# Router's steps ahead of the last tiles' features, first expert weights in four transfers

### What is the reference?

```python
x = x + gnn(layernorm(x), edge_index, edge_attr, lin_w, lin_b, conf_w, conf_b)
z = layernorm(x)
pooled = z.mean(axis=1)
h = gelu(pooled @ router_w1.T + router_b1)
route = softmax(h @ router_w2.T + router_b2)
idx_s, idx_t = argmax(route[:, :4]), argmax(route[:, 4:])
spatial_out  = spatial_experts(ln(z, norm_s), idx_s, ...)   # 8 heads, 512 features
temporal_out = temporal_experts(ln(z, norm_t), idx_t, ...)  # causal
z = z + cross_mha(spatial_out, temporal_out, ...)
z = z + mlp(ln(z, norm_mlp))
return x + z
```

### What does the change do?

Four things are done. PE computes the router's hidden product before it turns the last two tiles, and turns two blocks ahead of the router's second product and two behind it. ACT does its Gelu first, scales one block, does the Exp, and then scales the other three blocks. DVE does all of the router's steps first and then the splits of the last tiles. SP reads only the spatial number before it issues the key weights, as four transfers of 256 KB (rows of 2 KB instead of 8 KB), each with its own semaphore; the temporal number and two small biases come next, and the spill of the last two tiles after these. DVE splits the weights by quarters, and PE waits for quarter k before the products that use it. The computation is the same.

```diff
@@ -259,7 +259,7 @@
         xb_ready, var_ready, std_ready = sem("xb_ready"), sem("var_ready"), sem("std_ready")
         x0_ready, z0_ready, spilled, x0_in, x0b_ready = (
             sem(s) for s in ("x0_ready", "z0_ready", "spilled", "x0_in", "x0b_ready"))
-        keys_split = sem("keys_split")
+        keys_in, keys_split = [sem(f"keys_in{k}") for k in range(KD)], sem("keys_split")
         r_pool, r_poolc, r_hid, r_gelu, r_log, r_max, r_exp, r_idx = (
             sem(s) for s in ("r_pool", "r_poolc", "r_hid", "r_gelu", "r_log", "r_max", "r_exp", "r_idx"))
         zT_done, zT_act, zT_dve, spb_in, tmb_in = (sem(s) for s in ("zT_done", "zT_act", "zT_dve", "spb_in", "tmb_in"))
@@ -452,14 +452,15 @@
 
             sp.wait_ge(r_idx, 1)
             si = sp.value_load(chosen[0:1, 0:1], min_val=0, max_val=3)
+            ds = bass.ds
+
+            sp.wait_ge(w_taken, SPK)
+            for k in range(KD):
+                sp.dma_start(w_in[:, k, :], A["sp_w"][ds(si, 1), 1, :, k].rearrange("a p o -> p (a o)")).then_inc(keys_in[k], 16)
             ti = sp.value_load(chosen[0:1, 1:2], min_val=0, max_val=3)
-            ds = bass.ds
-
-            sp.wait_ge(r_hid, 1)
-            load(SPK, A["sp_w"][ds(si, 1), 1].rearrange("a p k o -> p (a k) o"))
-            spill(2)
             sp.dma_start(sp_b[:, :, :], A["sp_kqb"][ds(si, 1)].rearrange("a p u k -> p (a u) k")).then_inc(spb_in, 16)
             sp.dma_start(sp_ob[:, :], A["sp_ob"][ds(si, 1)].rearrange("a p k -> p (a k)")).then_inc(spb_in, 16)
+            spill(2)
             sp.dma_start(v_b[:, 0, :], A["sp_vb"][ds(si, 1), :].rearrange("a (k p) -> p (a k)", p=128), allow_slow_non_contiguous=True).then_inc(rows_in["SPV"], 16)
             sp.dma_start(tm_b[:, :, :], A["tm_kqpb"][ds(ti, 1)].rearrange("a p u k -> p (a u) k")).then_inc(tmb_in, 16)
             load(SPQ, A["sp_w"][ds(si, 1), 0].rearrange("a p k o -> p (a k) o"))
@@ -529,7 +530,7 @@
             def split(unit):
 
                 hi, lo = split_weights(unit)
-                pool.wait_ge(w_loaded, 16 * (unit + 1))
+                pool.wait_ge(w_loaded, 16 * unit)
                 link(g.tensor_scalar(w_in, w_in, WS, 1.0, ALU.mult, ALU.mult))
                 link(g.tensor_scalar(hi, w_in, 1.0, 1.0, ALU.mult, ALU.mult))
                 link(g.tensor_tensor(lo, w_in, hi, ALU.subtract))
@@ -712,15 +713,15 @@
 
                 f = FBASE[name]
                 hi, lo = split_weights(unit)
-                if unit == SPK:
-                    pe.wait_ge(keys_split, 1)
-                else:
+                if unit != SPK:
                     pe.wait_ge(w_split, unit + 1)
                 with pe.Fori(0, 2) as mm:
                     for b in range(2):
                         m = mm * 2 + b
                         pe.wait_ge(accF_read, m + (f + 1))
                         for k in range(KD):
+                            if unit == SPK:
+                                pe.wait_ge(keys_split, k + 1)
                             for i, (w, v) in enumerate(((hi, x[0]), (hi, x[1]), (lo, x[0]))):
                                 for s, e in SPLITS:
                                     last = mm_(PS[:, b * ACC + s:b * ACC + e], w[:, k, ds(m * 128, 128)], v[:, k, s:e],
@@ -780,10 +781,10 @@
                                    start=(t == 0 and k == 0), stop=(t == NT - 1), skip_group_check=True)
                 return last
 
-            def turned_tiles(i):
+            def turned_tiles(i, blocks=range(KD)):
                 s, e = BATCHES[i]
                 pe.wait_ge(z0_ready, e)
-                for m in range(KD):
+                for m in blocks:
                     if i:
                         pe.wait_ge(zT_act, KD * (i - 1) + m + 1)
                     for t in range(s, e):
@@ -802,15 +803,16 @@
             turned_tiles(1)
             summed(9)
             means(2).then_inc(r_pool, 1)
-            turned_tiles(2)
             pe.wait_ge(rw_in, 16)
             pe.wait_ge(r_poolc, 1)
             for k in range(KD):
                 last = mm_(PS[:, O_BANK:O_BANK + 1], rw1[:, k, :], pooled[:, k:k + 1], start=(k == 0), stop=(k == KD - 1))
             last.then_inc(r_hid, 1)
+            turned_tiles(2, range(2))
             pe.wait_ge(cols_in, 16 * 6)
             pe.wait_ge(r_gelu, 1)
             mm_(PS[0:1, T_BANK:T_BANK + 8], hid[:, :], rw2[:, :], start=True, stop=True).then_inc(r_log, 1)
+            turned_tiles(2, range(2, KD))
 
             def to_features(z, done_before):
 
@@ -1095,10 +1097,10 @@
                 for t in range(s, e):
                     a_(x0[:, t, :], x1[:, t, :], ACT.Identity, scale=rstd2[:, 0, t:t + 1], bias=nmr[:, t:t + 1]).then_inc(x0_ready, 1)
 
-            def first_features(i):
+            def first_features(i, blocks=range(KD)):
                 s, e = BATCHES[i]
                 at = slice(TP * s, TP * e)
-                for m in range(KD):
+                for m in blocks:
                     act.wait_ge(zT_done, KD * i + m + 1)
                     for dst, weight in ((xs32[m], 0), (xt32[m], 2)):
                         last = a_(dst[:, at], PS[:, TURN_BANKS[m]:TURN_BANKS[m] + TP * (e - s)], ACT.Identity,
@@ -1118,11 +1120,12 @@
             first_features(1)
             first_norm(2)
             a_(idle, zero_col[0:1, :], ACT.Gelu)
-            first_features(2)
             act.wait_ge(r_hid, 1)
             a_(hid[:, :], PS[:, O_BANK:O_BANK + 1], ACT.Gelu, bias=rb1[:, :]).then_inc(r_gelu, 1)
+            first_features(2, range(1))
             act.wait_ge(r_max, 1)
             a_(rt[0:1, 1, :], rt[0:1, 0, :], ACT.Exp, bias=rt[0:1, 2, 0:1], accum_out=rt[0:1, 2, 1:2]).then_inc(r_exp, 1)
+            first_features(2, range(1, KD))
 
             act.sem_inc(accF_read, 2)
 
@@ -1517,14 +1520,10 @@
 
             dve.wait_ge(r_pool, 1)
             v.tensor_scalar(pooled[:, :], PS[:, T_BANK:T_BANK + KD], 1.0 / N, None, ALU.mult).then_inc(r_poolc, 1)
-            split_turned(2, 0)
-            split_turned(2, 1)
             dve.wait_ge(cols_in, 16 * 6)
             dve.wait_ge(r_log, 1)
             link(v.tensor_tensor(rt[0:1, 0, :], PS[0:1, T_BANK:T_BANK + 8], rb2[:, :], ALU.add))
             v.tensor_reduce(rt[0:1, 2, 0:1], rt[0:1, 0, :], AX.X, ALU.max, negate=True).then_inc(r_max, 1)
-            split_turned(2, 2)
-            split_turned(2, 3)
             dve.wait_ge(r_exp, 1)
             link(v.reciprocal(rt[0:1, 2, 2:3], rt[0:1, 2, 1:2]))
             link(v.tensor_scalar(rt[0:1, 1, :], rt[0:1, 1, :], rt[0:1, 2, 2:3], None, ALU.mult))
@@ -1535,11 +1534,18 @@
             link(v.tensor_reduce(rt[0:1, 5, 0:2], rt[0:1, 4, :].rearrange("p (a b) -> p a b", a=2), AX.X, ALU.max))
             v.tensor_scalar(chosen[:, :], rt[0:1, 5, 0:2], -1.0, 4.0, ALU.mult, ALU.add).then_inc(r_idx, 1)
 
-            dve.wait_ge(w_loaded, 16 * (SPK + 1))
-            link(v.tensor_scalar(WH[SPK % SLOTS], w_in, WS, None, ALU.mult))
-            link(v.scalar_tensor_tensor(WL[SPK % SLOTS], w_in, WS, WH[SPK % SLOTS], ALU.mult, ALU.subtract))
+            def first_weights(k):
+                dve.wait_ge(keys_in[k], 16)
+                link(v.tensor_scalar(WH[SPK % SLOTS][:, k, :], w_in[:, k, :], WS, None, ALU.mult))
+                v.scalar_tensor_tensor(WL[SPK % SLOTS][:, k, :], w_in[:, k, :], WS, WH[SPK % SLOTS][:, k, :], ALU.mult,
+                                       ALU.subtract).then_inc(keys_split, 1)
+
+            for m in range(KD):
+                split_turned(2, m)
+            for k in range(KD):
+                first_weights(k)
+            dve.wait_ge(keys_split, KD)
             dve.sem_inc(w_taken, 1)
-            dve.sem_inc(keys_split, 1)
 
             dve.wait_ge(spb_in, 32)
             dve.wait_ge(tmb_in, 16)
```

### What does the profiler show before the change?

How to read it: one execution, slowest core, us unless ns; L and a number is a source line. 1 busy time by engine, 2 the same in 40 slices (tenths; PEclk the granted TensorE clock), 3 DMA queues, 4 the chain that set the end, 5 groups by cost and what they waited for, 6 DMA issues and landing times.

```text
span 1603.5 us, 37689 instructions
## 1 busy us (share of the span) xinstructions
PE 1458.6 (91%) x15322; PEld 889.3 (55%) x15322; DVE 1082.0 (67%) x1606; ACT 800.7 (50%) x1099; POOL 398.4 (25%) x233
## 2 busy tenths in 40 slices
PE   4978799499999999899999989999999997799898
PEld 3756567254556565554455655446565564455565
DVE  6699966365888887463788749569889865565200
ACT  4369833221877878412467651237878781222000
POOL 2030032250122112540011134411211226584000
PEclk9989999699999999999999999999999999799999
DMA  4000041220000000020000000310000002401000
GB/s 123 1 1 2 9 113 53 79 79 1 2 2 2 2 2 2 28 86 1 2 2 2 2 28 27 90 34 2 2 2 2 2 2 68 101 27 53 13 26 26
DMA packets 12237, 44.20 MB, mean 28 GB/s; under 512 B 3693, under 2 KB 3943, under 8 KB 8646
## 3 DMA queue, kind: packets, MB, share of 16 engines
q1 hardware_dynamic: 10775, 39.47, 8.3%
q10 hardware_dynamic: 1308, 2.56, 0.7%
HBM read 34.35 MB, written 7.68 MB: 26 GB/s over the span
## 4 chain that ended last, share of the span: by engine, by line
PE 66%; DVE 16%; issue 9%; ACT 5%; PEld 1%; DMA 1%; POOL 1%; DVEq 0%; ACTq 0%; SPq 0%; POOLq 0%
PE PS L726 18%; PE PS L759 8%; PE PS L851 7%; PE PS L868 7%; PE PS L741 5%; DVE arena L1431 4%; PE PS L927 4%; PE PS L771 4%; DVE arena L1573 3%; PE PS L931 3%; PE PS L929 3%; ACT arena L1180 2%; PE PS L853 2%; DVE arena L1563 1%; POOL arena L571 1%
## 5 line engine op out<-in xcount | busy, mean ns | idle before, releaser
L726 PE MATMUL PS<-arena 128*128 128x512 f16 (+1 forms) x1728 | 316.7, 346 | 30.6 <-DVEq L1542 16.6
L1573 DVE TENSOR_REDUCE arena<-PS 128x2 f32<-128x1024 f32 (+7 forms) x316 | 313.0, 997 | 32.6 <-PE PS L868 25.2
L1171 ACT ACTIVATE arena<-PS 128x1024 f32<-128x1024 f32 (+4 forms) x324 | 266.4, 822 | 113.0 <-PE PS L853 82.4
L571 POOL TENSOR_TENSOR arena<-arena 128x708 f16<-128x708 f32 (+9 forms) x81 | 136.3, 1683 | 687.6 <-ACT arena L1180 687.6
L1563 DVE TENSOR_TENSOR arena<-arena 128x708 f16<-128x708 f32 (+7 forms) x243 | 239.5, 986 | 61.7 <-ACT arena L1180 59.0
L1180 ACT ACTIVATE arena<-arena 128x1024 f16<-128x1024 f32 (+4 forms) x324 | 275.4, 851 | 0.0
L726 PEld LDWEIGHTS PS<-arena 128*128 x1728 | 170.6, 99 | 176.2 <-issue 42.1
L927 PEld LDWEIGHTS PS<-arena 128*128 128x128 f16 (+1 forms) x2040 | 183.1, 97 | 122.0 <-issue 90.5
L927 PE MATMUL PS<-arena 128*128 128x65 f16 (+1 forms) x2040 | 220.2, 195 | 24.9 <-DVE arena L1608 13.8
L851 PE MATMUL PS<-arena 64*128 64x354 f16 (+8 forms) x1944 | 218.3, 330 | 2.3 <-ACT arena L1188 2.1
L929 PE MATMUL PS<-arena 128*128 128x64 f16 (+1 forms) x2040 | 217.8, 192 | 0.0
(11 more groups left out here) (216 smaller groups left out, 1639.5 us busy)
## 6 DMA issues: line engine op xcount, KB each, us to landing
arena<-x_spill SPq DMA_DIRECT2D x2, 2240.0 KB
arena<-in_tm_w SPq DMA_DIRECT2D x4, 1024.0 KB, 4.8
arena<-in_up_w SPq DMA_DIRECT2D x4, 1024.0 KB, 4.9
arena<-in_dn_w SPq DMA_DIRECT2D x4, 1024.0 KB, 4.9
x_spill<-arena SPq DMA_DIRECT2D x4, 896.0 KB
arena<-in_sp_w SPq DMA_DIRECT2D x3, 1024.0 KB, 5.0
arena<-in_cr_w SPq DMA_DIRECT2D x3, 1024.0 KB, 4.9
out<-arena SPq DMA_DIRECT2D x10, 250.0 KB
```

The costliest lines, as they stand in the source:

```text
L726: last = mm_(PS[:, b * ACC + s:b * ACC + e], w[:, k, ds(m * 128, 128)], v[:, k, s:e], start=(k == 0 and i == 0), stop=(k == KD - 1 and i = ...
L1171: a_(e32[u % 3][0:rows_, :, 0:e - s], PS[0:rows_, at:at + 1024].rearrange("p (h c) -> p h c", h=2)[:, :, 0:e - s], ACT.Exp).then_inc(S["ex ...
L1573: v.tensor_reduce(part_max[g % 2][0:rows_, :, t - CHUNKS[c][0], r], PS[0:rows_, at0:at0 + 1024].rearrange("p (h c) -> p h c", h=2)[:, :, 0 ...
```

### How long did it take before?

| what | us |
|---|---|
| time, median of 3 runs (lowest, highest) | 1605.08 (1600.97, 1605.18) |
| profiled execution: time, span | 1605.26, 1603.5 |
| busy in the span: PE, DVE, ACT | 1458.6, 1082.0, 800.7 |
| PE idle ahead of the first key product | 16.56 |
| mean granted TensorE clock | 0.968 |
| DVE, splitting one turned block of the last two tiles: cast, subtraction, cast | 0.27 to 0.29, 0.42 to 0.78, 0.28 |
| ACT, Exp of the router and the read of its sum | 0.30, 0.19 |
| DVE, from the reciprocal after Exp to the chosen numbers | 296.26 to 298.15 |
| SP's issue of the four spill transfers behind the weights | 300.19 to 302.53 |

### What happened to the run time?

Faster: a run takes 0.51% less time than it did.

| | before | after |
|---|---|---|
| time, median of 8 runs (lowest, highest), us | 1604.86 (1600.97, 1606.60) | 1596.03 (1593.21, 1598.11) |
| profiled execution: time, span, us | 1605.26, 1603.5 | 1596.45, 1594.6 |
| ratio of the times, 95% interval | | 0.9949 (0.9939 to 0.9958) |

The kernel became 0.5% faster, 8.8 us by the medians. Line 1539 is now the first operation of a quarter's split.

What follows compares the result with a forecast made beforehand. TensorE's wait for the key weights was taken to bound this stretch; weights issued 2.5 us earlier and split by quarters start the product at 302.0 instead of 310.4, gaining 8.4 us: 1596.5 us, range 1592.5 to 1600.5.

Steps and rivals of the forecast that it cites:

- The place: Before the first key product: TensorE's wait for weights is all on the path; busy to 360 us afterwards, earlier start carries.
- The router: From pooled mean to weight issue: choice at 296.3 instead of 298.16, one read fewer saves 0.7, issue 2.5 us earlier.
- the closing steps: VectorE's last router steps before the choice: they take 1.9 us, giving the choice at 296.3.
- The first quarter: Key weights' load: VectorE splits the last tiles under the transfer to 300.6; the first quarter should lie there by then.
- The fear that each quarter would take as long as the whole: Key weights' queue: each quarter costs 6.42 us, the last lands at 322.9, time 1611 us; chance of slower 0.03.
- The split: VectorE's split of a quarter of the key weights: (1.28 + 2.30) / 4 = 0.9 us, with gaps 1.0.
- The start: First key product on TensorE: starts at about 302.0 instead of 310.4, a gain of 8.4 us.
- The clock: First key product: at its low clock TensorE uses a quarter more slowly than VectorE splits one.
- Slack: Behind the key weights: spill goes out at about 300.4, near its old time; next weights have over 10 us of slack.

### Why was the prediction right, and where it was off?

Main cause: TensorE had stood still for 16.56 us, waiting for the weights of the expert that the router had chosen, and now stands still for 9.18. Counted from the start of the pooled mean's operation, its first key product starts 7.87 us earlier (13.42 instead of 21.29): the router's choice comes 2.13 earlier, the queue issues the weights 0.64 sooner behind it, the first of them land 3.65 instead of 6.42 after their issue, and from there to the product it takes 1.88 instead of 4.21. The value products start 8.94 earlier; the time fell by 8.8 (ratio 0.9949, 0.9939 to 0.9958). With the engines' new order alone the kernel took 0.9981 of the old time and the product started 2.29 earlier; with the four transfers, the split by quarters and the queue's new order alone, it took 0.9960 and started 6.26 earlier. So the larger part lies behind the router's choice, not in the router.

Point by point:

- The place. The forecast said that the wait for the weights sets the end of this stretch and that an earlier start carries to the end. It does. Each kernel's gain at the product's start is within 1 us of its gain in time (before beside it: 1603.89):

| kernel | key product after the mean, us | earlier, us | time, us |
|---|---|---|---|
| before | 21.29 | | 1603.89 |
| engines' order alone | 19.00 | 2.29 | 1601.30 |
| changed, weights split whole | 17.61 | 3.68 | 1600.86 |
| quarters and queue's order alone | 15.03 | 6.26 | 1597.56 |
| changed, one transfer | 14.41 | 6.88 | 1596.84 |
| changed (run at another time, before 1604.86) | 13.42 | 7.87 | 1596.03 |

The start is read from one profile of each kernel, so a difference of less than 1 us between the two gains says nothing. Stretches that the change leaves alone differ by as much: the mean's operation starts at 287.86 to 290.01 in the six profiles, and from the first value product to the end it takes 1236.72 to 1237.66. In the changed kernel's profile the mean came 0.91 later than before and the last stretch took 0.87 less, which nearly cancel.

- The router. The forecast had the first transfer issued 2.5 us earlier; measured from the mean it is 2.77 (7.89 instead of 10.66): 2.13 from the choice, 0.64 from reading one number less. It took the closing steps from the kernel before at 1.9; they take 1.46 now. There one of them, on eight numbers, had run beside a subtraction of GpSimd (POOL), which makes the low part of the last tiles' turned blocks; now it runs alone. First the two rows before, then the one after:

```profile
296.42 0.66 POOL L587 TENSOR_TENSOR arena<-arena 128x250 f16<-128x250 f32 x1 [0.55 <-DVE arena L1491]
296.44 0.66 DVE L1530 TENSOR_SCALAR rt<-rt 1x8 f32<-1x8 f32 x1
```

```profile
295.66 0.22 DVE L1529 TENSOR_SCALAR rt<-rt 1x8 f32<-1x8 f32 x1
```

- The first quarter. It was to lie there when VectorE had split the last tiles. The two ended nearly together: in the changed kernel the last cast of the tiles starts at 301.14 and takes 0.28, and the quarter lands at 301.55. The forecast gave no reason why it would come sooner than the old transfer's 6.42, so that this term came out is luck. The runs show two reasons: with one transfer of 1 MB and the spill issued later, the transfer took 5.08; cut in four, the first quarter came after 3.65.
- The fear that each quarter would take as long as the whole. It did not come about: in the kernel that waits for all four and splits them whole, the last landed 4.07 after its issue, 13.61 after the mean; with the weights in one transfer and all else as changed, they landed at 12.97. Cutting the transfer in four made the end 0.64 later and the first part 1.43 earlier.
- The split. A quarter of the old split's time, about 1.0 with gaps, was forecast. (The 1.28 in its sum is not the first operation, which takes 1.24, but fits the time from the landing to the second operation; the sum stays 0.9.) The step that failed is that it took no account of GpSimd: the first quarter took 1.60, since its first operation took 0.86 instead of 0.43, beside a GpSimd subtraction of 0.66 that had begun 0.08 earlier. In two kernels, the one with the engines in their old order and the one with the weights in one transfer, GpSimd had ended its last such subtraction before, and the same operation took 0.43. So the new order took VectorE's meeting with GpSimd out of the router (0.44 gained) and put one into the first quarter's split (0.43 lost). The Trainium skill, in "SBUF — State Buffer", section "SBUF: two separate sides", says that VectorE and GpSimd share a pair of ports as an exclusive lock, which a VectorE operation takes in a mode with two ports or with two inputs in SBUF, and which is held for a whole instruction by the one that starts first. By that rule the operation would end at 301.49 + 0.66 + 0.42 = 302.57; it ended at 302.43, 0.14 sooner. The trace shows that the two ran at once and what it cost, not the lock itself.
- The start. 8.4 us earlier was forecast, 7.87 measured; the slow first split operation is 0.43 of the gap. From the quarter's split to the product the forecast added 0.4 without naming it; the hand-over took 0.26.
- The clock. The forecast used the low clock only to say that TensorE would not outrun the splits, which held; it left out that the low stretch could change. In this pair of profiles it went from 5.6 to 3.4 us, which gave 1.07 more between the key and the value products. That the predicted 1596.5 came so close to 1596.03 is thus partly luck, as this and the late start partly cancel.
- Slack. Nothing behind came to wait: the next weights' split by GpSimd starts at 312.10, and TensorE has no new wait between the key product's start and the value product.

### What carries over to other kernels?

Where an engine waits for one load and one preparation of it, cut both into the pieces in which the consumer uses them: here taking and preparing the load by quarters was worth 4.19 us of start (2.07 of it for not awaiting the last transfer), the cut of the transfer, with the preparation by quarters kept, only 0.99, and issuing other transfers later behind it 1.2 to 1.3. Look at what else the queue sends right behind a load that everything waits for, and at reads of numbers that this load does not need. Work that is moved under a wait can run into the first step after the wait, as the last tiles' work on GpSimd did here, so look at the first operation there, not only at the sum.

### What did the runs show that was not expected?

The time from the first key product to the first value product differed between the kernels, though the matrix work is the same: 55.52 us before, 54.45 after, 54.68 with the engines' order alone, 55.12 with the quarters alone, 55.20 with one transfer, 55.40 with the whole split. By the granted clock TensorE was at 1.2 GHz for 5.6, 3.4, 3.9, 4.8, 4.95 and 5.4 us of these, in the same order. Half of that taken off leaves 52.7 in all six, so the time at the low clock accounts for the whole spread, and TensorE's 16 new waits for quarters cost nothing that can be seen.

The length of the low stretch doesn't follow the idle time before it: 16.6 us of idleness came before 5.6, 14.8 before 3.9, 13.4 before 5.4, 10.3 before 4.8, 10.2 before 4.95, 9.2 before 3.4. The Trainium skill, in "TensorE: Matmul & The Clock Gate", section "What's actually happening", says that the number of matmuls at the low clock varies between runs of one kernel, and advises against fitting a model to one count. Here each kernel has one profile, so no run shows that for one kernel; whether the 1.07 us belong to the change or to the profile stays open.
